# Writing out all loops of a routed-attention kernel, and running the value products of two units in one go

## The diff under test

All pairs of all phases are written out with fixed addresses, with no loop on any engine. Because of that the projections of V and the scores read XT_hi and XT_lo where they lie, and the DMA copies of both into xt, with their waits, are gone. The value products of two units (units 2n and 2n+1) run together in the step of the second; they fill four probability buffers instead of two, and one evacuation takes both units' results (128x512 in the light phase, 128x256 in the heavy). The order of the stages and their lags stay.

```diff
-def loop(eng, phase, units, pairs):
-
-    stages, extra = phase
-    with eng.Fori(*pairs) as p:
-        for k in range(units):
-            for lag, f in stages:
-                f(p + (k - lag) // units, (k - lag) % units)
-            if extra is not None:
-                extra(p, k)
-
-
-def run_phases(eng, phase_a, phase_l, phase_h, a_to_l, l_to_h):
+def run_phases(phase_a, phase_l, phase_h, a_to_l, l_to_h):
 
 
 
     a_to_l, l_to_h = a_to_l.replace(" ", ""), l_to_h.replace(" ", "")
-    steps(phase_a, UNITS_A, 0, UNITS_A * LOOP_A[0])
-    loop(eng, phase_a, UNITS_A, LOOP_A)
-    ta, tl = UNITS_A * LOOP_A[1], 0
+    ta, tl = UNITS_A * PAIRS, 0
+    steps(phase_a, UNITS_A, 0, ta)
     for letter in a_to_l:
         if letter == "a":
             steps(phase_a, UNITS_A, ta, ta + 1)
@@ -81,9 +68,7 @@
             steps(phase_l, UNITS_LH, tl, tl + 1)
             tl += 1
     assert ta == A_END
-    steps(phase_l, UNITS_LH, tl, UNITS_LH * LOOP_L[0])
-    loop(eng, phase_l, UNITS_LH, LOOP_L)
-    steps(phase_l, UNITS_LH, UNITS_LH * LOOP_L[1], H_AT)
+    steps(phase_l, UNITS_LH, tl, H_AT)
     tl, th = H_AT, 0
     for letter in l_to_h:
         if letter == "l":
@@ -93,9 +78,7 @@
             steps(phase_h, UNITS_LH, th, th + 1)
             th += 1
     assert tl == L_END
-    steps(phase_h, UNITS_LH, th, UNITS_LH * LOOP_H[0])
-    loop(eng, phase_h, UNITS_LH, LOOP_H)
-    steps(phase_h, UNITS_LH, UNITS_LH * LOOP_H[1], H_END)
+    steps(phase_h, UNITS_LH, th, H_END)
...
-        xt = [[sb(f"xt{i}{s}", [P, N], F32R) for s in ("hi", "lo")] for i in two]
...
-        pt = [sb(f"pt{i}", [P, 512]) for i in two]
+        pt = [sb(f"pt{i}", [P, 512]) for i in range(4)]
...
-            def load_light(p, k):
-                b = 2 * p + k
-                at_least(sp, lt["Sp"], 4 * (b - 1))
-                sp.dma_start(xt[k][0][:, :].bitcast(F32), XT_hi[:, b, :].bitcast(F32)).then_inc(lt[f"xt{k}"], 16)
-                sp.dma_start(xt[k][1][:, :].bitcast(F32), XT_lo[:, b, :].bitcast(F32)).then_inc(lt[f"xt{k}"], 16)
-
-            with sp.Fori(0, PAIRS - 2) as p:
+            for p in range(PAIRS):
                 for k in range(2):
                     keep_rows(p, k)
-            sp.wait_ge(w_split, 3)
-            sp.wait_ge(a["xlo"], 2)
-            for k in range(2):
-                load_light(0, k)
-            for p in range(PAIRS - 2, PAIRS):
-                for k in range(2):
-                    keep_rows(p, k)
-            sp.wait_ge(a["xlo"], B)
-            with sp.Fori(1, PAIRS) as p:
-                for k in range(2):
-                    load_light(p, k)
 
 
             for k in range(2):
@@ -362,13 +326,8 @@
 
             def load_heavy(p, k):
                 b = 2 * p + k
-                at_least(sp, hv["vp"], 2 * (b - 1))
                 at_least(sp, hv["xqp"], b - 1)
-                if is_unit(b, 0, 1):
-                    sp.wait_ge(lt["Sp"], 4 * (B - 1 + b))
-                sp.dma_start(xt[k][0][:, :].bitcast(F32), XT_hi[:, b, :].bitcast(F32)).then_inc(hv[f"xt{k}"], 16)
-                sp.dma_start(xt[k][1][:, :].bitcast(F32), XT_lo[:, b, :].bitcast(F32)).then_inc(hv[f"xt{k}"], 16)
-                sp.dma_start(xh[k][:, :, :].rearrange("p c d -> p (c d)"), xh_dram[b]).then_inc(hv[f"xt{k}"], 16)
+                sp.dma_start(xh[k][:, :, :].rearrange("p c d -> p (c d)"), xh_dram[b]).then_inc(hv[f"xh{k}"], 16)
...
             def o_evac(p, k):
-                g, b, j = 8 * p + k, 2 * p + k // 4, k % 4
-                w, half = j // 2, j % 2
-                act.wait_ge(lt["Op"], g + 1)
-                at_least(act, lt["outp"], 2 * b + w - 1)
-                act.activation(oT[w][:, 2 * half:2 * half + 2, :],
-                               ps[6][:, 0:2 * P].rearrange("p (q t) -> p q t", q=2), ACT.Copy).then_inc(lt["oT"], 1)
+                if k % 2 == 0:
+                    return
+                window, w = 4 * p + k // 2, k % 4 // 2
+                act.wait_ge(lt["Op"], window + 1)
+                at_least(act, lt["outp"], window - 1)
+                act.activation(oT[w][:, :, :], ps[6][:, :].rearrange("p (q t) -> p q t", q=4), ACT.Copy)\
+                    .then_inc(lt["oT"], 1)
...
-                act.wait_ge(lt["Op"], g - 1)
+                act.wait_ge(lt["Op"], 4 * p + k // 2 - 1)
                 act.wait_ge(lt["PT"], g)
-                act.activation(pt[k % 2][:, :], ps[4 + k % 2][:, :], ACT.Copy).then_inc(lt["PT"], 1)
+                act.activation(pt[k % 4][:, :], ps[4 + k % 2][:, :], ACT.Copy).then_inc(lt["PT"], 1)
...
             def project_v(p, k):
-                b, w, par = 2 * p + k // 4, k % 4 - 2, b_par(k)
+                b, w = 2 * p + k // 4, k % 4 - 2
                 if w < 0:
                     return
                 if w == 0:
                     pe.wait_ge(lt["lo"], 4 * b + 2)
                 else:
                     pe.wait_ge(lt["v"], 2 * b + 1)
-                pe.wait_ge(lt[f"xt{par}"], 32 * (p + 1))
-                triple(ps[7][:, :], [t[:, w * P:(w + 1) * P] for t in xt[par]],
+                triple(ps[7][:, :], [t[:, b, w * P:(w + 1) * P] for t in (XT_hi, XT_lo)],
                        [v[:, :] for v in V_w]).then_inc(lt["vp"], 1)
 
             def scores(p, k):
@@ -865,7 +824,7 @@
...
-                       [t[:, w * P:(w + 1) * P] for t in xt[par]],
+                       [t[:, b, w * P:(w + 1) * P] for t in (XT_hi, XT_lo)],
...
             def values(p, k):
-                g, b, j, par = 8 * p + k, 2 * p + k // 4, k % 4, b_par(k)
-                w, half = j // 2, j % 2
+                if k % 2 == 0:
+                    return
+                g, window, w, par = 8 * p + k, 4 * p + k // 2, k % 4 // 2, b_par(k)
                 pe.wait_ge(lt["PT"], g + 1)
-                pe.wait_ge(lt["v"], 2 * b + w + 1)
-                if is_unit(g, 0):
+                pe.wait_ge(lt["v"], window + 1)
+                if is_unit(g, 1):
                     pe.wait_ge(r["rows"], 1)
-                at_least(pe, lt["oT"], g)
-                for q in range(2):
+                at_least(pe, lt["oT"], window)
+                for q in range(4):
                     for i in range(2):
-                        h = 4 * half + 2 * q + i
+                        h = 2 * q + i
                         mm = pe.matmul(ps[6][i * DH:(i + 1) * DH, q * P:(q + 1) * P],
                                        V[par][:, w, h * DH:(h + 1) * DH],
-                                       pt[k % 2][:, (2 * q + i) * P:(2 * q + i + 1) * P], start=True, stop=True)
+                                       pt[k % 4 - 1 + q // 2][:, (h % 4) * P:(h % 4 + 1) * P], start=True, stop=True)
                 mm.then_inc(lt["Op"], 1)
...
             def values_h(p, k):
+                if k % 2 == 0:
+                    return
                 g, b, j, par = 8 * p + k, 2 * p + k // 4, k % 4, b_par(k)
                 pe.wait_ge(hv["PT"], g + 1)
                 pe.wait_ge(hv["v"], 2 * b + 2)
-                if is_unit(g, 0):
-                    pe.wait_ge(lt["oT"], 8 * PAIRS)
-                at_least(pe, hv["oT"], g)
-                for w in range(C):
-                    for i in range(2):
-                        h = 2 * j + i
-                        mm = pe.matmul(ps[6][i * DH:(i + 1) * DH, 0:NQ], V[par][:, w, h * DH:(h + 1) * DH],
-                                       pt[k % 2][:, (2 * i + w) * P:(2 * i + w + 1) * P],
-                                       start=(w == 0), stop=(w == C - 1))
+                if is_unit(g, 1):
+                    pe.wait_ge(lt["oT"], 4 * PAIRS)
+                at_least(pe, hv["oT"], 4 * p + k // 2)
+                for n in range(2):
+                    for w in range(C):
+                        for i in range(2):
+                            h = 2 * (j - 1 + n) + i
+                            mm = pe.matmul(ps[6][i * DH:(i + 1) * DH, n * NQ:(n + 1) * NQ],
+                                           V[par][:, w, h * DH:(h + 1) * DH],
+                                           pt[k % 4 - 1 + n][:, (2 * i + w) * P:(2 * i + w + 1) * P],
+                                           start=(w == 0), stop=(w == C - 1))
                 mm.then_inc(hv["Op"], 1)
...
             def o_evac_h(p, k):
+                if k % 2 == 0:
+                    return
                 g, b, j, par = 8 * p + k, 2 * p + k // 4, k % 4, b_par(k)
-                dve.wait_ge(hv["Op"], g + 1)
-                if is_unit(g, 0):
+                dve.wait_ge(hv["Op"], 4 * p + k // 2 + 1)
+                if is_unit(g, 1):
                     dve.wait_ge(lt["outp"], 2 * B)
                 at_least(dve, hv["outp"], b - 1)
-                dve.tensor_copy(oT[par][:, j, :], ps[6][:, 0:NQ]).then_inc(hv["oT"], 1)
+                dve.tensor_copy(oT[par][:, j - 1:j + 1, :], ps[6][:, 0:2 * NQ].rearrange("p (q t) -> p q t", q=2))\
+                    .then_inc(hv["oT"], 1)
```

(45 more changed lines are left out.)

## The computation

```python
# 16 batches of 256 rows, 128 columns; all float32
x = x + gate * causal_attention(modulated layernorm(x))     # one head of 128
h = modulated layernorm(x)                                  # ffn input
def light_local_attn(x, gamma, wq, wkv, wo):                # windows of 128 rows, 8 heads of 64
    xn = rmsnorm(x, gamma)
    q, (k, v) = xn @ wq, split(xn @ wkv)
    attn = softmax(einsum('bwhid,bwhjd->bwhij', q * SCALE, k))
    return einsum('bwhij,bwhjd->bwhid', attn, v) @ wo
def route(x, token, n):                                     # 50 iterations of coordinate descent, then top_k
    ...
def heavy_attn(xq, context, scores_kv, ...):                # 128 routed queries on 256 keys, 8 heads of 64
    ...
    attn = softmax(einsum('bhid,bhjd->bhij', q, k))
    return einsum('bhij,bhjd->bhid', attn, v) @ wo
# output: x plus gate times (light result + heavy result scattered to the routed rows)
```

## Baseline

| Engine | busy us | share | busy tenths in 40 slices |
|---|---|---|---|
| TensorE matmul | 516.8 | 91% | 3588778659999999999999799999999999999996 |
| TensorE weight load | 428.7 | 76% | 1476656547888888888888587888888888888885 |
| VectorE | 399.1 | 70% | 6459999957888888888886974555655665565652 |
| ScalarE | 407.2 | 72% | 2378999667888898989888686666566566566562 |
| GpSimd | 229.4 | 40% | 6236677733333333333332332433333344333342 |

### Profiler output for the unedited kernel

How to read it: one execution, slowest core, us unless ns; L and a number is a source line. 1 busy time by engine, 2 the same in 40 slices (tenths; PEclk the granted TensorE clock), 3 DMA queues, 4 the chain that set the end, 5 groups by cost and what they waited for, 6 DMA issues and landing times.

```text
span 567.3 us, 14031 instructions
## 1 busy us (share of the span) xinstructions
PE 516.8 (91%) x3955; PEld 428.7 (76%) x3955; DVE 399.1 (70%) x1360; ACT 407.2 (72%) x1544; POOL 229.4 (40%) x281
## 2 busy tenths in 40 slices
PE   3588778659999999999999799999999999999996
PEld 1476656547888888888888587888888888888885
DVE  6459999957888888888886974555655665565652
ACT  2378999667888898989888686666566566566562
POOL 6236677733333333333332332433333344333342
PEclk9999999878999999999999999999999999999999
DMA  9820000101000000000000000111111111111000
GB/s 242 333 87 10 30 28 19 65 21 38 21 20 19 20 21 19 18 18 18 20 20 20 20 30 29 47 39 39 39 38 39 38 37 37 39 44 50 24 10 28
DMA packets 25037, 24.58 MB, mean 43 GB/s; under 512 B 2752, under 2 KB 24016, under 8 KB 24736
## 3 DMA queue, kind: packets, MB, share of 16 engines
q1 hardware_dynamic: 23808, 22.32, 12.0%
q0 software_dynamic: 432, 1.31, 0.7%
q10 hardware_dynamic: 752, 0.40, 0.3%
HBM read 11.41 MB, written 4.23 MB: 28 GB/s over the span
## 4 chain that ended last, share of the span: by engine, by line
PE 73%; DVE 3%; issue 2%; ACT 1%; POOL 1%; POOLq 0%; ACTq 0%; DVEq 0%
PE bank L711 13%; PE bank L713 10%; PE bank L712 10%; PE bank L894 6%; PE bank L1010 6%; PE bank L965 6%; PE bank L997 5%; PE bank L912 5%; PE bank L880 5%; PE bank L1026 2%; PE bank L944 2%; PE bank L1035 1%; PE bank L955 1%; ACT pr L629 1%; DVE left L1336 0%
## 5 line engine op out<-in xcount | busy, mean ns | idle before, releaser
L466 POOL TENSOR_TENSOR pr<-pr,rinv 128x512 f32<-128x512 f32 x64 | 66.6, 1040 | 142.5 <-DVE rinv L1311 142.5
L481 POOL TENSOR_TENSOR pr<-pr,rinv 128x512 f32<-128x512 f32 x64 | 66.6, 1040 | 130.4 <-DVE rinv L1427 130.3
L629 ACT ACTIVATE pr<-bank,nmx 128x128 f32<-128x128 f32 x256 | 90.0, 370 | 5.0 <-DVE nmx L1305 5.0
L681 ACT ACTIVATE pr<-bank,nmx 128x256 f32<-128x256 f32 x128 | 59.4, 472 | 26.6 <-DVE nmx L1421 26.6
L1305 DVE TENSOR_REDUCE nmx<-bank 128x4 f32<-128x512 f32 x64 | 43.9, 686 | 31.2 <-PE bank L713 31.1
L629 ACT ACTIVATION_READ_ACCUMULATOR pr<-bank,nmx 128x1 f32 x256 | 54.0, 211 | 0.0
L1421 DVE TENSOR_REDUCE nmx<-bank 128x2 f32<-128x512 f32 x64 | 43.8, 685 | 10.0 <-PE bank L713 10.0
L894 PE MATMUL bank<-pt,V 128*64 128x128 f32 x512 | 42.1, 285 | 1.0 <-ACT pt L650 0.7
L880 PE MATMUL bank<-ident,pr 128*128 128x128 f32 x256 | 39.0, 275 | 4.3 <-POOL pr L466 4.3
L1010 PE MATMUL bank<-pt,V 128*64 128x128 f32 x512 | 42.1, 285 | 0.0
L965 PE MATMUL bank<-xq,T_w 128*128 128x128 f32 x256 | 40.7, 282 | 0.4 <-ACT xq L658 0.4
(11 more groups left out here) (253 smaller groups left out, 1573.6 us busy)
## 6 DMA issues: line engine op xcount, KB each, us to landing
mod_bc<-mod_rows_scratch SPq DMA_DIRECT2D x1, 3072.0 KB, 11.3
X<-in_L_attn_x SPq DMA_DIRECT2D x4, 512.0 KB, 8.7
xh_scratch<-xhs SPq DMA_DIRECT2D x16, 128.0 KB, 1.7
xt0hi<-XT_hi SPq DMA_DIRECT2D x16, 128.0 KB, 2.0
xt0lo<-XT_lo SPq DMA_DIRECT2D x16, 128.0 KB, 2.0
xt1hi<-XT_hi SPq DMA_DIRECT2D x16, 128.0 KB, 2.0
xt1lo<-XT_lo SPq DMA_DIRECT2D x16, 128.0 KB, 2.0
xh<-xh_scratch SPq DMA_DIRECT2D x16, 128.0 KB, 2.2
```

What stands on the lines that cost most here:

```text
L466: pool.tensor_tensor(q, q, rinv[k % 4][:, :, None].broadcast_to([P, 4, P]), ALU.mult)\
L481: pool.tensor_tensor(q, q, rinv[k % 4][:, 0:2, None].broadcast_to([P, 2, N]), ALU.mult)\
L629: act.activation(pr[k % 4][:, i * P:(i + 1) * P], ps[2 + k % 2][:, i * P:(i + 1) * P], ACT.Exp, bias=nmx[k % 4][:, i:i + 1], accum_out=sum ...
L681: act.activation(pr[k % 4][:, i * N:(i + 1) * N], ps[2 + k % 2][:, i * N:(i + 1) * N], ACT.Exp, bias=nmx[k % 4][:, i:i + 1], accum_out=sum ...
```

## On the chip

Run time went down by 4.1%.

The changed kernel took 547.38 us (median of 4 runs, 545.69 to 548.02); the kernel before took 570.14 us in the same comparison. The ratio is 0.9587, 95% interval 0.9562 to 0.9612, which is 22.8 us less. The profiled executions' spans are 567.3 and 543.8 us, so the traces show 23.5 us.

What follows compares the result with a forecast made beforehand. TensorE was taken as the bound, its steps times their spacing. From 570.3 us the prediction took 15.6 us (17.6 for merging less 2 for the selection) and 2.5 us for phase A: about 552 us, 8 in 10 between 545 and 561.

Steps and rivals of the forecast that it cites:

- 17.6 us for merging: Light and heavy phases: 32 of 64 groups of value products disappear in each, 32 x 0.3 + 32 x 0.25 us.
- The limit: From about a quarter of the span on, TensorE is busy nine tenths or more; time is its steps times their spacing.
- ScalarE kept up: ScalarE, next limit at eight to nine tenths in the light phase, should keep up, evacuating one full bank for two units.
- The strongest way to the other side: Values come in bursts, U pieces late, TensorE waits 0.35 us in each of 64 unit pairs: 574 us; chance slower 0.04.
- The price of a group: Each group of value products that disappears gives TensorE back about 0.25 to 0.32 us for entering and leaving half width.
- The term that failed most: Heavy phase: 0.1 us estimated for entering half-width products plus about 0.15 us for leaving; 32 groups at 0.25 us.
- The 2 us taken off for the selection: Stretch around the selection: 2 us of the merging gain deducted because TensorE waits there.
- Loops, copies and phase A: Loops show no TensorE gap, little waited for XT copies; latency-bound phase A may gain 2 to 3 us from fixed addresses.

## Review

### Why the prediction was right

The forecast was 552 us, between 545 and 561 us, from 17.6 us for merging, 2 us off, and 2.5 us for the rest. Measured: 547.38 us, 22.8 us less.

**The main cause** is the change of width of TensorE's weights. The value products use 64 columns of the array, all work around them 128. Each separate run of them costs TensorE extra time going in and coming out, 0.34 to 0.35 us in all. With the value products of two units in one go, 64 of 128 such runs disappear. With the value products put back apart and everything else of the change left in, the kernel takes 567.79 us; merged alone, with the old loops and copies, it takes 551.07 us, 20.8 us less than before. With products of 128 columns, merged and apart take 584.23 and 585.01 us: without a change of width there is nothing to gain by merging.

**The limit** was read rightly. TensorE is busy without a gap in the steady part of both phases (25.00 of the 25 us from 200 us on, before and after), so time taken off its sequence came off the end. ScalarE kept up: in the 25 us from 200 us on it is busy for 23.06 us after, 22.22 us before, with its 32 evacuations of 595 ns (median) in place of 64 of 378 ns. The strongest way to the other side, that TensorE would wait some 0.35 us in each pair of units for late evacuations, did not come about; the steady steps show no such wait.

**The price of a group** was sized low. It was put at 0.3 us in the light and 0.25 us in the heavy phase. The traces show 0.35 us (a light batch with two groups fewer takes 13.04 us instead of 13.74 us) and 0.34 us (12.41 us instead of 13.09 us): 32 x 0.35 + 32 x 0.34 = 22.1 us against the 17.6 us of the forecast. The term that failed most is that of the heavy phase: 0.1 us for entering and 0.15 us for leaving, and nothing else. Both of these came out: scores to value products took 0.21 us and scores to transposes take 0.12 us now, 0.09 us for entering, and a group took 0.59 us to the next start where its eight pieces now take 0.44 us, 0.15 us for leaving. What the sum left out is that the work behind a group was slower too: the transposes after a group took 0.50 us to the next start and take 0.44 us now, the gather products 0.54 us and now 0.44 us. In the light phase a group behind the projection of V shows it too: 0.09 us on the way in, but the 128x512 product behind the group took 0.33 us and takes 0.24 us now.

The Trainium skill, page "TensorEngine Tiling (Array Packing)", section "Tiling Modes", says that changing the tiling mode, and not just the tile, drains the engine. The trace agrees in part: no weight is loaded for 0.17 us on the way out of the half-width products in both phases, and for 0.17 or 0.37 us on the way in in the light phase, in the kernel before and after, and no such stop stands between the pieces that alternate between the two halves of the array. On the way in in the heavy phase the timeline marks no stop, though the products start 0.09 us later. That these stops are the engine draining is not something a trace here can tell.

**The 2 us taken off for the selection** were about right in size, but not for the reason given. In that stretch, from the 28th projection of V to the first gather products, six groups disappear, which would be 2.1 us; the lead grew only from 12.6 to 13.2 us. So some 1.5 us were lost there (1.1 us with merging alone). The forecast took them off because TensorE waits there. The longest wait did not grow: it was 2.9 us and is 2.7 us. What changed is the clock behind it. In the changed kernel TensorE was granted 0.50 (1.2 GHz) from about 303 to 306 us, right behind that wait, and a 128x512 product started every 0.43 us; before, the granted clock stayed at 1.00 there and it was 0.23 us. The kernels with merging alone and with the loops written out alone show the low clock there too, the one with the value products put back apart does not. So the merging is not needed for it, its cause stays open, and that the deduction came out is in part luck.

**Loops, copies and phase A** were put at 2.5 us. Written out alone, the kernel took 567.25 us, 5.0 us less (3.3 to 6.9 us); the changed kernel against merging alone gives 0.9636 - 0.9587, or 2.8 us; the profiled spans of before and of the written-out kernel differ by 1.2 us. The term is of the right size, between 1 and 5 us. Some 0.04 us per heavy batch in the loop can be placed. In phase A the traces show 3.9 us, but they also show another clock: from 100 to 136 us TensorE was granted 0.81 on average before and 0.91 after. Across the kernels that were run, phase A ended later where this clock was lower (134.7 us at 0.81, 130.8 us at 0.91). How the rest divides between fixed addresses, the missing DMA copies and the clock was not settled, as they were never taken apart.

### What to carry to other kernels

Where TensorE is the limit, look in its timeline for borders between products of different width (128*128 and 128*64 in the profile's lines): the start-to-start time of the border minus that of the same group beside work of its own width is the price, here 0.35 us for in and out together. Count the step behind the group as well, as it can be slower too. Half-width products are still worth it (eight more pieces in a run took 0.44 us, and at full width 0.85 us, half of the 1.71 us of sixteen), so gather them into long runs, even at the price of more buffers and later evacuation, as long as the wait for the last of them stays hidden behind a step of other work.

### What was not expected of the hardware

Within a run of 64-column float32 products that alternate between the two halves, a piece starts every 0.054 us, half of the 0.11 us at 128 columns; yet with two borders around each group of eight (0.79 us in all) most of the advantage over full width (0.85 us, half of the 1.71 us that sixteen took) was gone before the change. A light batch, four groups of eight, took 13.74 us before and 14.13 us with full-width groups: 0.10 us a group is all that half width gave.

Also, the same phase A, word for word, ended at different times: its last XT_lo started at 130.8 us in the changed kernel, 132.1 us with its value products apart, and 133.8 and 134.7 us in the two kernels with full-width products. The mean granted clock of TensorE from 100 to 136 us was 0.91, 0.91, 0.86 and 0.81 in these four. So effects of 1 to 3 us in that phase can't be read from one profile each, and the granted clock is to be read beside them. The same holds for the stretch around the selection: behind an idle time of 2.7 us the granted clock fell to 0.50 in the changed kernel, behind one of 2.9 us it fell to 0.50 with the loops written out alone, and behind one of 2.9 us it stayed at 1.00 in the kernel before.
